# A small gate weight loaded once per row and spread over the partitions by TensorE, in an eight-core gated linear attention block

## The chip, the cores and the metric

One Trainium2 chip, all 8 cores. Every core runs the same program on its own half sequence and its own copies of the weights; nothing is exchanged between cores. The metric is the time of the slowest core in microseconds (us) of device time, as a median over runs. A profile is one profiled execution, and its page shows the slowest core.

## The reference, cut to what matters

```python
x = L0_attn_x                                   # (4, 1024, 256)
x = x + gla(layernorm(x), Wq, Wk, Wv, Wg, gk_w1, gk_w2, gk_b2, g_norm_w, Wo)
x = x + ffn(layernorm(x), U1, V1, b1, U2, V2, b2)

# inside gla: the gate of every token and key column, through a product of rank 16
gk = jax.nn.log_sigmoid(x @ gk_w1 @ gk_w2 + gk_b2) / GATE_NORM    # gk_w1 (256, 16), gk_w2 (16, 256)
Bcum = jnp.cumsum(gk, axis=3)                   # in chunks; scales q and k by exp(+-Bcum)
# then a recurrence over chunks, an RMS norm over each head, a silu gate and the product with Wo
# ffn: x @ U1 @ V1 + b1, gelu, @ U2 @ V2 + b2
```

## The kernel before, in words

**Tiling.** Core c takes 512 tokens (4 tiles of 128) of one of the four sequences as OWN, and the 512 tokens ahead of them, in reverse order, as PRE (zeros for a first half). PRE serves only to build the state at the border. All weights and tokens are float32; products are taken on float32r parts, a rounded part (`_hi`) and its rest (`_lo`), so that most products appear three times.

**The gate weights.** `small` is one DRAM tensor of 128 rows and 323 columns, loaded into the tile `pack` by ScalarE's queue (L324). It holds w1 written twice side by side for each of the two chunks of the 256 inputs (64 columns), w2 repeated for eight groups of 16 partitions (256 columns), the gate's bias (2) and the norm's weight (1). ScalarE copies w1, widened by a broadcast to four groups of 32 columns, into `w1_split` (L392), and w2 into `w2_split` (L393), both rounded to float32r. VectorE then overwrites every second 16 columns of `w1_split` with the rest (L522), and GpSimd every second 32 partitions of `w2_split` with the rest of w2 (L286, two instructions). In this way one product (`gate_low`, L718) gives eight copies of x @ w1, and one more (`gate_z`, L727) contracts over all 128 partitions and so adds up the pairs of parts.

**Queues.** SyncE's queue (SP) loads, in this order: x_pre in four tiles of 128 KB (L220), wk, x_own in two parts, wq, wv, wg, wo, v1, u1, b1, u2, v2, b2 (L223), and stores the result at the end. ScalarE's queue loads `small` alone.

**The order of work.** Every engine follows an order written out by hand.

- TensorE waits for a tile of zeros, makes 20 warm-up products of 128 columns (`warm_up(20)`, L930), waits for the constants of GpSimd, transposes the four normalized tiles of PRE (`transpose_tokens`, L706), then makes one warm-up product, the high product of wk with PRE (L739), `gate_low(PRE)` (L718), more of wk (L739), the transposes of OWN (L706), waits for `w2_lo`, and makes `gate_z(PRE)` (L727). From there the projections, scores, values, output and feed-forward follow each other.
- VectorE takes the moments of the four PRE tiles (L474, L477), two tiles at a time, and then normalizes tiles 0 and 1 (L489), splits w1 (L522), normalizes tiles 2 and 3 (L489), takes the rests of the transposed tiles (L497), the moments of OWN (L474) and the factors `shift` (L483), and the rest of `lowT_pre` (L502).
- ScalarE loads its table, issues the load of `small`, waits for it and makes `w1_split`, `w2_split`, `neg_bias` and `norm_scale` (L392 to L395), waits for wk and rounds it (`wk_hi`, L389), then copies the transposed PRE out of PSUM (L331), normalizes OWN (L336) and copies `lowT_pre` (L340).
- GpSimd sets the constants (L246 to L261; `ident`, a unit matrix, is ready after L254), takes the inverse roots of PRE's variances (L274), then splits w2 (L286), and goes on with OWN (L272, L274).

PSUM has eight banks, and each use has a number written by hand. Warm-up products write bank 7, PRE's keys use banks 3 and 4.

Of the kernel before, what the change touches and what calls it, by code (L numbers as in the profile page):

```python
# [21 lines left out]
ALU = mybir.AluOpType  # L22
ACT = mybir.ActivationFunctionType
F32 = mybir.dt.float32
F32R = mybir.dt.float32r
U32 = mybir.dt.uint32

P = 128
# [6 lines left out]
DK, DV, R = 256, 512, 16  # L35
# [5 lines left out]
KC = D // P  # L41
# [4 lines left out]
LOW = 2 * R  # L46
GROUPS = P // LOW
# [1 line left out]
SCALE = float(dk) ** -0.5  # L49


W1_AT, W2_AT = 0, KC * LOW
ZB_AT = W2_AT + DK
NW_AT = ZB_AT + MC
SMALL = NW_AT + 1


def build(nc, x_own, x_pre, small, wq_d, wk_d, wv_d, wg_d, wo_d, u1_d, v1_d, b1_d, u2_d, v2_d, b2_d, out):
    with ExitStack() as ctx:
        def sb(name, *shape, dtype=F32):  # L60
            return ctx.enter_context(nc.sbuf_tensor(name, list(shape), dtype))
# [5 lines left out]
        def sem(name):  # L67
            return ctx.enter_context(nc.semaphore(name))

        def flat(t):  # L70
            return t.rearrange("p a b -> p (a b)")

        banks = [ctx.enter_context(nc.psum_tensor(f"bank{i}", [P, 512], F32)) for i in range(8)]
# [2 lines left out]


        pack = sb("pack", P, SMALL)
        w1 = pack[:, W1_AT:W2_AT].rearrange("p (k g r) -> p k g r", k=KC, g=1).to_broadcast([P, KC, GROUPS, LOW])
        w2 = pack[:, W2_AT:ZB_AT]  # L80
        gate_bias, norm_w = pack[:, ZB_AT:NW_AT], pack[:, NW_AT:SMALL]

        w1_split, w2_split = sb("w1_split", P, KC, GROUPS, LOW, dtype=F32R), sb("w2_split", P, DK, dtype=F32R)
        raw = {"wk": sb("wk", P, KC, DK), "wq": sb("wq", P, KC, DK), "wv": sb("wv", P, KC, DV), "wg": sb("wg", P, KC, DV),
               "wo": sb("wo", P, HEADS, D)}
        u1, v1, u2, v2 = sb("u1", P, KC, P), sb("v1", P, FC, P), sb("u2", P, FC, RF), sb("v2", P, D)
        raw["v1"] = v1
        b1, one = sb("b1", P, FC, P), sb("one", P, 1)
# [3 lines left out]
        ident, causal, zeros = sb("ident", P, P), sb("causal", P, P), sb("zeros", P, P)  # L92
# [50 lines left out]


        x_in = [[sem(f"x_in_{g}{h}") for h in range(n)] for g, n in zip(BOTH, (2, 4))]
        loads = ("small", "wk", "wq", "wv", "wg", "wo", "u1", "v1", "b1", "u2", "v2", "b2")
        in_of = {n: sem(f"in_{n}") for n in loads}
        hi_of, lo_of = {n: sem(f"hi_{n}") for n in split}, {n: sem(f"lo_{n}") for n in split}
        w1_hi, w1_lo, w2_hi, w2_lo = map(sem, ("w1_hi", "w1_lo", "w2_hi", "w2_lo"))
        wo_scaled, wo_hi, wo_lo, bias_hi, bias_lo, ones_done = map(sem, ("wo_scaled", "wo_hi", "wo_lo", "bias_hi", "bias_lo", "ones_done"))  # L150
        xn_hi, xn_lo, shift_done = sem("xn_hi"), sem("xn_lo"), sem("shift_done")
        consts, filled, zeros_done, probs_zero = map(sem, ("consts", "filled", "zeros_done", "probs_zero"))
# [20 lines left out]
        low2_ps, qT_done, ff_ps, res_done, stored = map(sem, ("low2_ps", "qT_done", "ff_ps", "res_done", "stored"))  # L173


        WARM_BANK = 7
        XT_BANKS = ((5, 6), (0, 1))
        LOW_BANK = (2, 2)
        Z_BANK = ((0, 1), (0, 1))
# [64 lines left out]
        def _(pool):  # L244
# [36 lines left out]
            pool.wait_ge(rstd_done[PRE], 2)  # L281
            pool.wait_ge(xn_done[PRE], NT)
            pool.wait_ge(w2_hi, 1)
            for group in range(1, GROUPS, 2):
                rows = slice(group * LOW, (group + 1) * LOW)
                pool.tensor_tensor(w2_split[rows, :], w2[rows, :], w2_split[rows, :].bitcast(F32), ALU.subtract).then_inc(w2_lo, 1)  # L286
# [35 lines left out]
        def _(act):  # L322
            act.preload_act_table_set("softplus")
            act.dma_start(pack[:, :], small).then_inc(in_of["small"], 16)  # L324

            def take_xT(g):

                for i in range(len(XT_BANKS[g])):
                    act.wait_ge(xT_ps[g], i + 1)
                    normed, t = normed_T(g, i)  # L330
                    act.activation(xT_p[g][0][:, :, t], normed, ACT.Copy).then_inc(xT_hi[g], 1)  # L331
# [57 lines left out]
                act.activation(flat(split[name][0][:, :, :]), flat(raw[name][:, :, :]), ACT.Copy).then_inc(hi_of[name], 1)  # L389

            act.wait_ge(in_of["small"], 16)
            act.activation(w1_split[:, :, :, :], w1, ACT.Copy).then_inc(w1_hi, 1)  # L392
            act.activation(w2_split[:, :], w2, ACT.Copy).then_inc(w2_hi, 1)  # L393
            act.activation(neg_bias[:, :], gate_bias, ACT.Copy, scale=-1.0).then_inc(neg_done, 1)
            act.activation(norm_scale[:, :], norm_w, ACT.Copy, scale=float(dv) ** 0.5).then_inc(norm_scaled, 1)  # L395
            weight_hi("wk")
# [69 lines left out]
        def _(dve):  # L466
# [4 lines left out]
            def norm_moments(g, js):  # L471
                for j in js:
                    dve.wait_ge(x_in[g][j * len(x_in[g]) // NT], 16)
                    dve.bn_stats(stats[g][:, j, :], x[g][:, j, :]).then_inc(stats_done[g], 1)  # L474
                for j in js:
                    dve.wait_ge(stats_done[g], j + 1)
                    dve.bn_aggr(mv[g][:, j, :], stats[g][:, j, :]).then_inc(mv_done[g], 1)  # L477
# [8 lines left out]
            def norm(g, js, n):  # L486
                dve.wait_ge(rstd_done[g], n)
                for j in js:
                    dve.tensor_scalar(xn[g][:, j, :], x[g][:, j, :], mv[g][:, j, 0:1], rstd[g][:, j:j + 1],  # L489
                                      ALU.subtract, ALU.mult).then_inc(xn_done[g], 1)  # L490
# [18 lines left out]
            def scan_cum(m):  # L509
# [3 lines left out]
                for j in range(NT):  # L513
                    g = soft[OWN][:, m, j * P:(j + 1) * P]
                    dve.tensor_tensor_scan(cum[:, m, j, MID + 1:], ones, g[:, MID:], 0.0, ALU.mult, ALU.add).then_inc(cum_done, 1)
                    dve.tensor_tensor_scan(cum[:, m, j, MID - 1::-1], ones, g[:, MID - 1::-1], 0.0, ALU.mult, ALU.subtract).then_inc(cum_done, 1)  # L516

            norm_moments(PRE, (0, 1))
            norm_moments(PRE, (2, 3))
            norm(PRE, (0, 1), 1)  # L520
            dve.wait_ge(w1_hi, 1)
            dve.tensor_tensor(w1_split[:, :, :, R:], w1[:, :, :, R:], w1_split[:, :, :, R:].bitcast(F32), ALU.subtract).then_inc(w1_lo, 1)  # L522
            norm(PRE, (2, 3), 2)
            rest_xT(PRE, (0,))
            norm_moments(OWN, (0, 1))
# [165 lines left out]
        def _(pe):  # L691
            mm = nc.tensor.matmul
# [234 lines left out]
            def warm_up(n):  # L927

                for _ in range(n):
                    mm(banks[WARM_BANK][:, 0:P], zeros[:, :], zeros[:, :], start=True, stop=True)  # L930

            pe.wait_ge(zeros_done, 1)
            warm_up(20)
            pe.wait_ge(consts, 2)
            transpose_tokens(PRE)
            warm_up(1)
# [79 lines left out]
def chunk_rows(w):  # L1016

    w = np.asarray(w)
    return np.ascontiguousarray(w.reshape(-1, P, w.shape[1]).transpose(1, 0, 2))
# [52 lines left out]
```

## Time and profile before

| | us |
|---|---|
| median of 3 runs (lowest to highest) | 78.93 (78.5 to 79.28) |
| the profiled execution, its own time | 79.08 |
| span of its slowest core, core 3 | 77.3 |
| spans of its eight cores | 75.1 to 77.3 |
| PE (TensorE) busy, share of the span | 69.7, 90% |
| DVE (VectorE), ACT (ScalarE), POOL (GpSimd) busy | 48.2, 42.3, 28.3 |
| bytes read from HBM by a core | 4.75 MB |

The span of a core runs from its first to its last instruction; the time of the execution is 1.78 us longer than the longest span. A line like L389 is a line of the kernel. PE is a product, PEld the load of its stationary operand, SPq and ACTq are DMAs that SyncE and ScalarE issue. A float32 product of TensorE stands as two records. Behind a piece of a timeline stands, in brackets, how long the engine was idle before it and what ended that.

### The profile page before, as it was taken

To read this page: it belongs to the slowest core of one execution; us is meant where nothing else is said; L and a number is where in the kernel's file an instruction comes from. 1 tells how busy PE (TensorE), PEld (TensorE's weight loads), DVE (VectorE), ACT (ScalarE), POOL (GpSimd) and SP (SyncE) were. 2 spreads that over 40 slices of the span, in tenths; PEclk is the share of its full clock that TensorE was granted. 3 is DMA by queue.
4 is the path that set the end of the run, shared out by engine and by line. 5 is a ranking of instruction groups with operands and counts; after the bars stand their busy time and mean duration, and the time that the engine had idled before them with its cause. 6 is when DMAs were issued, how large, how long until landed. Compare 5 with 4: busy or idle time off the path is not lost.

```text
span 77.3 us, 1352 instructions; the slowest of 8 cores (75.1 to 77.3 us)
## 1 busy us (share of the span) xinstructions
PE 69.7 (90%) x480; PEld 58.4 (75%) x480; DVE 48.2 (62%) x121; ACT 42.3 (55%) x99; POOL 28.3 (37%) x52
## 2 busy tenths in 40 slices
PE   4999457977999999999999999999999999999940
PEld 4999334736788888798899898788997987677620
DVE  0060669418979999998170889397996894140460
ACT  5040053599738997899860005998429347548000
POOL 5604158766074039920000000887025306920000
PEclk9999999999999999999999999999999999999999
DMA  0856999999700000000000000000000000000043
GB/s 3 232 141 155 269 307 282 335 354 193 176 11 0 8 0 4 4 4 0 0 8 0 0 0 0 0 0 0 8 0 0 0 0 0 0 8 0 0 144 128
DMA packets 3111, 5.37 MB, mean 69 GB/s; under 512 B 352, under 2 KB 1888, under 8 KB 3104
## 3 DMA queue, kind: packets, MB, share of 16 engines
q1 hardware_dynamic: 2960, 5.11, 23.6%
q10 hardware_dynamic: 144, 0.17, 0.7%
q8 instruction: 4, 0.07, 0.3%
q14 instruction: 3, 0.02, 0.1%
HBM read 4.75 MB, written 0.52 MB: 68 GB/s over the span
## 4 chain that ended last, share of the span: by engine, by line
PE 73%; DVE 6%; ACT 2%; POOL 1%; issue 1%; POOLq 0%
PE bank L739 8%; PE bank L696 5%; PE bank L832 5%; PE bank L917 5%; PE bank L698 5%; PE bank L697 5%; PE bank L872 4%; PE bank L790 4%; PE bank L907 3%; PE bank L842 3%; PE bank L808 3%; PE bank L887 3%; PE bank L925 3%; PE bank L859 2%; PE bank L908 2%; PE bank L850 2%
## 5 line engine op out<-in xcount | busy, mean ns | idle before, releaser
L930 PE MATMUL bank<-zeros 128*128 128x128 f32 x42 | 7.8, 369 | 1.1 <-POOL zeros L246 1.1
L930 PEld LDWEIGHTS bank<-zeros 128*128 128x128 f32 x42 | 7.6, 282 | 1.1 <-POOL zeros L246 1.1
L363 ACT ACTIVATE sq<-bank 128x128 f32<-128x128 f32 x16 | 4.2, 292 | 7.5 <-PE bank L842 7.4
L307 POOL TENSOR_TENSOR meansq<-ssq,eps_sum 128x4 f32<-128x4 f32 x4 | 0.8, 202 | 15.5 <-ACT sq L363 15.5
L474 DVE BATCH_NORM_STATS2 stats_pre<-x_pre 128x6 f32<-128x256 f32 x4 | 1.7, 419 | 7.1 <-DMA x_pre<-x_pre_dram 7.1
L619 DVE SCALAR_TENSOR_TENSOR gate<-bank,rrms,gate 128x128 f32<-128x128 f32 x16 | 4.5, 345 | 1.9 <-POOL rrms L309 1.3
L597 DVE COPY_PREDICATED probs<-causal,bank 128x512 f32<-128x512 uint32 x4 | 2.7, 734 | 4.5 <-PE bank L832 2.5
L907 PE MATMUL bank<-lowT_own,v_hi 128*128 128x256 f32 x16 | 4.2, 298 | 0.0
L309 POOL TENSOR_TENSOR rrms<-meansq,neg_half 128x4 f32<-128x4 f32 x4 | 4.0, 1008 | 0.3
L872 PE MATMUL bank<-wo,wg 128*128 128x256 f32 x16 | 4.1, 380 | 0.0
L832 PE MATMUL bank<-vals,probs 128*128 128x128 f32 x32 | 4.1, 281 | 0.0
L832 PEld LDWEIGHTS bank<-vals,probs 128*128 128x128 f32 x32 | 3.7, 191 | 0.3 <-issue 0.3
L297 POOL TENSOR_TENSOR xn_pre_lo<-xn_pre,xn_pre_hi 128x1024 fp32r<-128x1024 f32 x1 | 2.4, 2422 | 4.2 <-DVE cum L516 4.2
L908 PE MATMUL bank<-lowT_pre,v_lo 128*128 128x256 f32 x16 | 3.9, 282 | 0.0
L313 POOL TENSOR_TENSOR var<-mv,eps 128x1 f32<-128x1 f32 x4 | 0.9, 224 | 7.5 <-DVE mv L633 7.5
L363 ACT ACTIVATION_READ_ACCUMULATOR sq<-bank 128x1 f32 x16 | 3.6, 223 | 0.0
L907 PEld LDWEIGHTS bank<-lowT_own,v_hi 128*128 128x128 f32 x16 | 3.0, 189 | 0.7 <-DVE lowT_own L644 0.7
L696 PE MATMUL bank<-wg_hi,xT_own_hi 128*128 128x512 f32 x8 | 3.4, 429 | 0.0
L265 POOL TENSOR_TENSOR wv_lo<-wv,wv_hi 128x1024 fp32r<-128x1024 f32 x1 | 2.4, 2400 | 2.8 <-DVE after L507 2.8
L346 ACT ACTIVATE soft<-bank,neg_bias 128x512 f32<-128x512 f32 x4 | 2.5, 684 | 1.4 <-PE bank L727 1.4
L648 DVE COPY qT<-bank 128x256 f32<-128x256 f32 x2 | 0.8, 425 | 4.0 <-PE bank L917 4.0
L336 ACT ACTIVATE xn_own<-x_own,shift,rstd_own 128x256 f32<-128x256 f32 x4 | 2.2, 594 | 2.0 <-DVE shift L483 1.9
(177 smaller groups left out, 208.5 us busy)
## 6 DMA issues: line engine op xcount, KB each, us to landing
x_pre<-x_pre_dram SPq DMA_DIRECT2D x4, 128.0 KB, 3.6
x_own<-x_own_dram SPq DMA_DIRECT2D x2, 256.0 KB, 7.3
wv<-wv_dram SPq DMA_DIRECT2D x1, 512.0 KB, 8.8
wg<-wg_dram SPq DMA_DIRECT2D x1, 512.0 KB, 10.6
wo<-wo_dram SPq DMA_DIRECT2D x1, 512.0 KB, 10.3
v<-v_dram SPq DMA_DIRECT2D x1, 512.0 KB, 12.4
out<-x_pre SPq DMA_DIRECT2D x4, 128.0 KB, 1.9
wk<-wk_dram SPq DMA_DIRECT2D x1, 256.0 KB, 6.8
```

What stands on the lines that cost most here:

```text
L309: pool.tensor_tensor(rrms[:, j, :], meansq[:, j, :], neg_half[:, :], ALU.pow).then_inc(rrms_done, 1)
L363: s = act.activation(sq[:, hh, e], banks[SCORE_BANK[pair][hh]][:, e], ACT.Square, accum_out=ssq[:, j, 2 * m + hh:2 * m + hh + 1])
L619: yj = dve.scalar_tensor_tensor(out=y[:, j, e], in0=banks[SCORE_BANK[pair][hh]][:, i * dv:(i + 1) * dv], scalar=rrms[:, j, 2 * m + hh:2 * ...
L696: mm(dst, left[0], right[0], start=first, stop=False)
L697: mm(dst, left[0], right[1], start=False, stop=False)
L698: return mm(dst, left[1], right[0], start=False, stop=last)
L739: s = mm(banks[bank[m]][:, :], split[name][w][:, k, m * P:(m + 1) * P], xT_p[g][t][:, k, :], start=(w == t == k == 0), stop=(w == 1 and k ...
L832: s = mm(banks[SCORE_BANK[pair][hh]][:, i * dv:(i + 1) * dv], probs[:, hh, i, :], vals[:, j, h * dv:(h + 1) * dv], start=(i == 0), stop=Fa ...
L872: s = mm(banks[PROJ_BANK[j]][:, 0:D], yT[j][:, h * P:(h + 1) * P], raw["wo"][:, h, :], start=(h == 0), stop=(h == HEADS - 1))
L907: mm(h, split["v1"][0][:, 2 * b + i, :], pT[:, t], start=True, stop=False)
L908: s = mm(h, split["v1"][1][:, 2 * b + i, :], pT_one[:, t], start=False, stop=True)
L930: mm(banks[WARM_BANK][:, 0:P], zeros[:, :], zeros[:, :], start=True, stop=True)
```

## The change

w2 leaves `small` and is a DRAM tensor of its own, of 16 rows and 256 columns. ScalarE's queue loads it right behind `small`, into a tile of 16 partitions. `small` keeps w1 once (32 columns), the bias and the norm's weight: 35 columns instead of 323. VectorE copies the 16 x 16 corner of the unit matrix eight times side by side into `spread`, ahead of its moments. TensorE's 20 warm-up products become 10, then a product of `spread` with the 16 rows of w2 into bank 4 (the eight copies of w2, one below the other), and 8 more. ScalarE copies that bank twice: rounded into `w2_split`, and as it is into the tile `w2`, from which GpSimd takes the rest; GpSimd waits for both. w1 is widened by ScalarE's broadcast to eight groups of 16 columns instead of four of 32, and VectorE splits every second of the eight.

```diff
-W1_AT, W2_AT = 0, KC * LOW
-ZB_AT = W2_AT + DK
+W1_AT = 0
+ZB_AT = KC * R
...
-        w1 = pack[:, W1_AT:W2_AT].rearrange("p (k g r) -> p k g r", k=KC, g=1).to_broadcast([P, KC, GROUPS, LOW])
-        w2 = pack[:, W2_AT:ZB_AT]
+        w1 = pack[:, W1_AT:ZB_AT].rearrange("p (k g r) -> p k g r", k=KC, g=1)
+        w2_rows, w2, spread = sb("w2_rows", R, DK), sb("w2", P, DK), sb("spread", R, P // R, R)
...
-        w1_split, w2_split = sb("w1_split", P, KC, GROUPS, LOW, dtype=F32R), sb("w2_split", P, DK, dtype=F32R)
+        w1_split, w2_split = sb("w1_split", P, KC, 2 * GROUPS, R, dtype=F32R), sb("w2_split", P, DK, dtype=F32R)
...
-        WARM_BANK = 7
+        WARM_BANK, W2_BANK = 7, 4
...
             pool.wait_ge(w2_hi, 1)
+            pool.wait_ge(w2_taken, 1)
...
             act.dma_start(pack[:, :], small).then_inc(in_of["small"], 16)
+            act.dma_start(w2_rows[:, :], w2_d).then_inc(in_of["w2"], 16)
...
             act.wait_ge(in_of["small"], 16)
-            act.activation(w1_split[:, :, :, :], w1, ACT.Copy).then_inc(w1_hi, 1)
-            act.activation(w2_split[:, :], w2, ACT.Copy).then_inc(w2_hi, 1)
+            act.activation(w1_split[:, :, :, :], w1.to_broadcast([P, KC, 2 * GROUPS, R]), ACT.Copy).then_inc(w1_hi, 1)
+            act.wait_ge(w2_ps, 1)
+            act.activation(w2_split[:, :], banks[W2_BANK][:, 0:DK], ACT.Copy).then_inc(w2_hi, 1)
+            act.activation(w2[:, :], banks[W2_BANK][:, 0:DK], ACT.Copy).then_inc(w2_taken, 1)
...
+            dve.wait_ge(consts, 1)
+            dve.tensor_copy(spread[:, :, :], ident[0:R, 0:R].rearrange("p (g r) -> p g r", g=1).to_broadcast([R, P // R, R])).then_inc(spread_done, 1)
             norm_moments(PRE, (0, 1))
...
-            dve.tensor_tensor(w1_split[:, :, :, R:], w1[:, :, :, R:], w1_split[:, :, :, R:].bitcast(F32), ALU.subtract).then_inc(w1_lo, 1)
+            dve.tensor_tensor(w1_split[:, :, 1::2, :], w1.to_broadcast([P, KC, GROUPS, R]), w1_split[:, :, 1::2, :].bitcast(F32), ALU.subtract).then_inc(w1_lo, 1)
...
+            def copies_of_w2():
+
+                pe.wait_ge(spread_done, 1)
+                pe.wait_ge(in_of["w2"], 16)
+                mm(banks[W2_BANK][:, 0:DK], flat(spread[:, :, :]), w2_rows[:, :], start=True, stop=True).then_inc(w2_ps, 1)
+
             pe.wait_ge(zeros_done, 1)
-            warm_up(20)
+            warm_up(10)
+            copies_of_w2()
+            warm_up(8)
```

## Rows read from the trace of the kernel before

**Rows 1.** The cores: span of each and its mean granted clock.

```profile
core 1: 76.6 us, clock 1.000
...
core 3: 77.3 us, clock 1.000
...
core 5: 75.9 us, clock 1.000
core 6: 76.4 us, clock 0.994
```

**Rows 2.** The chain that ended last, core 3: by engine, then pieces (start us, us, what).

```profile
PE 73%; DVE 6%; ACT 2%; POOL 1%; issue 1%; POOLq 0%
...
17.95 0.69 PE bank L727 x2
...
57.56 1.73 PE bank L872 x8
...
72.42 1.94 PE bank L925 x8
```

**Rows 3.** The timeline of core 3 to 17 us: start us, us, engine, line, operation.

```profile
0.83 0.39 ACTq L324 DMA_DIRECT2D pack<-small_dram  x1
...
1.06 7.46 PE L930 MATMUL bank<-zeros 128*128 128x128 f32 x40 [1.06 <-POOL zeros L246]
...
1.67 0.29 POOL L254 TENSOR_SCALAR_AFFINE_SELECT ident<-ident 128x128 f32<-128x128 f32 x1 [0.24 <-POOL one L252]
...
4.19 0.43 DVE L474 BATCH_NORM_STATS2 stats_pre<-x_pre 128x6 f32<-128x256 f32 x1 [4.19 <-DMA x_pre<-x_pre_dram]
4.45 0.42 ACT L392 ACTIVATE w_split<-pack 128x256 fp32r<-128x256 f32 x1 [2.37 <-DMA pack<-small_dram]
...
5.08 0.19 ACT L394 ACTIVATE neg_bias<-pack 128x2 f32<-128x2 f32 x1
...
8.50 0.43 DVE L474 BATCH_NORM_STATS2 stats_pre<-x_pre 128x6 f32<-128x256 f32 x1 [2.60 <-DMA x_pre<-x_pre_dram]
...
9.50 0.63 ACT L389 ACTIVATE wk_hi<-wk 128x512 fp32r<-128x512 f32 x1 [4.14 <-DMA wk<-wk_dram]
...
9.59 0.67 PE L706 MATMUL bank<-ident,xn_pre 128*128 128x128 f32 x4 [1.07 <-DVE xn_pre L489]
9.68 0.28 DVE L522 TENSOR_TENSOR w_split<-pack,w_split 128x128 fp32r<-128x128 f32 x1
...
10.29 0.60 ACT L331 ACTIVATE xT_pre_hi<-bank 128x512 fp32r<-128x512 f32 x1 [0.16 <-PE bank L706]
```

**Rows 4.** The timeline of core 5: the fourth tile of x_pre, and gate_z.

```profile
7.09 0.43 DVE L474 BATCH_NORM_STATS2 stats_pre<-x_pre 128x6 f32<-128x256 f32 x1 [1.29 <-DMA x_pre<-x_pre_dram]
...
16.55 0.69 PE L727 MATMUL bank<-lowT_pre,w_split 128*128 128x512 f32 x2 [0.86 <-DVE lowT_pre L502]
```

**Rows 5.** The timeline of core 6: fourth tile, transposes, gate_z.

```profile
6.17 0.43 DVE L474 BATCH_NORM_STATS2 stats_pre<-x_pre 128x6 f32<-128x256 f32 x1 [0.33 <-DMA x_pre<-x_pre_dram]
...
8.58 1.04 PE L706 MATMUL bank<-ident,xn_pre 128*128 128x128 f32 x8
...
16.59 0.70 PE L727 MATMUL bank<-lowT_pre,w_split 128*128 128x512 f32 x2 [0.86 <-DVE lowT_pre L502]
```

**Rows 6.** The timeline of core 1: wk rounded, and gate_z.

```profile
9.14 0.63 ACT L389 ACTIVATE wk_hi<-wk 128x512 fp32r<-128x512 f32 x1 [3.60 <-DMA wk<-wk_dram]
...
17.03 0.71 PE L727 MATMUL bank<-lowT_pre,w_split 128*128 128x512 f32 x2 [0.86 <-DVE lowT_pre L502]
```

**Rows 7.** DMA of core 3 from 2 to 4 us, then its queues.

```profile
DMA packets 489, 0.48 MB, mean 242 GB/s; under 512 B 49, under 2 KB 489, under 8 KB 489
...
q10 hardware_dynamic: 142, 0.16, 26.2%
```

**Rows 8.** Core 3 by windows of one us: busy (x records) of each engine, clock, DMA share, GB/s.

```profile
4.00:5.00 1.00, 1.00 (x6) 1.00 (x6) 0.48 (x2) 0.55 (x2) 0.00 (x0) 1.00 0.52 131
...
7.00:8.00 1.00, 1.00 (x11) 1.00 (x10) 0.00 (x0) 0.00 (x0) 0.00 (x0) 1.00 0.76 216
```

More of the change, by code:

```diff
@@ L49, with build @@
 SCALE = float(dk) ** -0.5
-W1_AT, W2_AT = 0, KC * LOW
-ZB_AT = W2_AT + DK
+W1_AT = 0
+ZB_AT = KC * R
 NW_AT = ZB_AT + MC
 SMALL = NW_AT + 1
-def build(nc, x_own, x_pre, small, wq_d, wk_d, wv_d, wg_d, wo_d, u1_d, v1_d, b1_d, u2_d, v2_d, b2_d, out):
+def build(nc, x_own, x_pre, small, w2_d, wq_d, wk_d, wv_d, wg_d, wo_d, u1_d, v1_d, b1_d, u2_d, v2_d, b2_d, out):
     with ExitStack() as ctx:
@@ L145, in build @@
         x_in = [[sem(f"x_in_{g}{h}") for h in range(n)] for g, n in zip(BOTH, (2, 4))]
-        loads = ("small", "wk", "wq", "wv", "wg", "wo", "u1", "v1", "b1", "u2", "v2", "b2")
+        loads = ("small", "w2", "wk", "wq", "wv", "wg", "wo", "u1", "v1", "b1", "u2", "v2", "b2")
         in_of = {n: sem(f"in_{n}") for n in loads}
@@ L149, in build @@
         w1_hi, w1_lo, w2_hi, w2_lo = map(sem, ("w1_hi", "w1_lo", "w2_hi", "w2_lo"))
+        w2_ps, w2_taken, spread_done = map(sem, ("w2_ps", "w2_taken", "spread_done"))
         wo_scaled, wo_hi, wo_lo, bias_hi, bias_lo, ones_done = map(sem, ("wo_scaled", "wo_hi", "wo_lo", "bias_hi", "bias_lo", "ones_done"))
@@ L1034 @@
     w1, w2 = np.asarray(L0_attn_gk_w1), np.asarray(L0_attn_gk_w2)
-    small[:, W1_AT:W2_AT] = chunk_rows(np.concatenate([w1, w1], axis=1)).reshape(P, KC * LOW)
-    small[:, W2_AT:ZB_AT] = np.tile(w2, (P // R, 1))
+    small[:, W1_AT:ZB_AT] = chunk_rows(w1).reshape(P, KC * R)
     small[:, ZB_AT:NW_AT] = np.asarray(L0_attn_gk_b2).reshape(MC, P).T
@@ L1043 @@
     shared = {
-        "small": small,
+        "small": small, "w2": w2,
         "wq": chunk_rows(L0_attn_Wq), "wk": chunk_rows(L0_attn_Wk), "wv": chunk_rows(L0_attn_Wv), "wg": chunk_rows(L0_attn_Wg),
```

## The prediction

> **What bounds the kernel now.** I read the view of the cores first: one program, eight spans, 77.3 us on core 3 and down to 75.9 among the rows shown [rows 1]. The metric takes the slowest, so the question is what makes the cores differ. Next the chain that ended last, on core 3: from gate_z at 17.95 us to the last products at 72.42 us it is TensorE nearly without a gap (73% of 77.3 us, which is 56.4, just that stretch) [rows 2], and nothing of that part is touched by the change. So I set the start of gate_z against the span, core by core: 17.95 and 77.3 on core 3, 16.55 and 75.9 on core 5, 17.03 and 76.6 on core 1, 16.59 and 76.4 on core 6 [rows 1, 2, 4, 5, 6]. The difference is 59.35, 59.35, 59.57 and 59.8 us: a constant within 0.5. What a core loses or gains it does ahead of gate_z, and the change lies there.
>
> Then the timelines of the first 18 us, to see what sets gate_z. Three things do, each on other cores:
>
> - A, the fourth tile of x_pre. VectorE takes its moments before it normalizes anything. From that instruction to gate_z it takes 9.45 us on core 3 (8.50 to 17.95) and 9.46 on core 5 (7.09 to 16.55) [rows 2, 3, 4].
> - B, the end of the warm-up. On core 6 the fourth tile is used at 6.17, but the transposes begin at 8.58, without any idle time of TensorE ahead of them; gate_z follows 8.01 us later [rows 5].
> - C, wk. ScalarE rounds it before it copies the transposed tiles out. On core 1 from 9.14 to gate_z at 17.03, 7.89 us [rows 6].
>
> So gate_z = max(A + 9.45, B + 8.01, C + 7.89). On core 3: 8.50 + 9.45 = 17.95, the bound; the warm-up ended at 8.52, so 16.6; wk at 9.50 + 7.89 = 17.39 [rows 3]. The slowest core is bound by the arrival of a transfer, with wk 0.56 us behind it and the warm-up 1.35 us.
>
> **The change part by part.**
>
> 1. The bytes. `small` goes from 128 rows of 1292 B to 128 rows of 140 B, w2 adds 16 rows of 1 KB: 161.5 - 17.5 - 16 = 128 KB fewer (131,000 B). They go ahead of the tiles of x_pre, on another queue but in the same time: from 2 to 4 us queue 10 moved 142 packets, 26.2% of the time of 16 engines, 0.262 x 32 us / 142 = 59 ns each [rows 7]. How much earlier does the fourth tile land? At the mean rate of those two microseconds, 242 GB/s [rows 7], 131 KB take 0.54 us. At the rate of core 3 from 4 to 5 us, 131 GB/s [rows 8], they would take 1.0 us; that is the upper end. The lower end is 0 or slightly below: if a packet costs what it cost before whatever its size, 128 packets stay and 16 are added (16 x 59 ns over 16 engines, 0.06 us lost). I take 0.54, since the bytes that go are moved in that stretch and not later. wk, behind x_pre in the queue, comes as much earlier, and so does everything after it.
>
>  The Trainium skill, in "DMA: Bandwidth & Descriptors", Specifications, puts the smallest transfer at line rate at 512 B and says that below it a DMA engine reads, modifies and writes. It speaks against the 140 B rows; no row of this profile has such loads in number, and it is weighed as a rival below.
>
> 2. TensorE ahead of the transposes. Off: 2 warm-up products of 128 columns. On: one float32 product of 256 columns. Four products of 256 columns of the output take 1.73 us, 0.43 each [rows 2], and at that pace one of 128 columns is 0.22. The 20 warm-ups took 7.46 us, 0.37 each [rows 3]: most ran at half the pace (6 records in the window from 4 to 5 us, 11 in that from 7 to 8, at a granted clock of 1.00 in both [rows 8]). At either pace one product of 256 columns costs what two of 128 cost, so the sum is 0, and B stays at 8.5 on the late cores. Ends: a stationary operand of 16 rows may save up to nothing or the price of a load beside the products, two waits may cost 0.1. I take 0, with -0.1 and +0.1 as ends.
>
> 3. The wait for w2 on TensorE. Behind it in TensorE's order stand 8 warm-ups and the transposes. Ten warm-ups at the slow pace (0.43) end at 1.06 + 4.3 = 5.3 us. The load is issued at 0.83 + 0.39 = 1.22; the old pack, ten times the bytes, was issued at 0.83 and in use at 4.45 [rows 3]. So w2 lies ready by 4.4 or earlier, 0.9 us before it is wanted: cost 0. If the cover is gone, each microsecond of lateness moves B by one; A leaves it about 0.8 us of room on core 3, and none on core 6.
>
> 4. `spread` on VectorE: one copy of 16 x 128, waiting for the unit matrix, ahead of the first moments. Nearest row: the split of w1, 128 x 128, 0.28 us; the unit matrix is ready at 1.67 + 0.29 = 1.96, and VectorE stands idle until the first tile at 4.19 [rows 3]. Cost 0; uncovered 0.1 to 0.3.
>
> 5. ScalarE. Before: w1, w2, bias, norm weight, 2 x 0.42 + 2 x 0.19 = 1.2 us from 4.45 [rows 3]. Now the second waits for the product: 1.06 + 10 x 0.43 + 0.85 = 6.2 at the slow pace, then two copies out of PSUM, each between 0.42 and 0.60 (the ends are the copy of 256 columns from SBUF and that of 512 from PSUM [rows 3]), and two of 0.19: done at 7.4 to 7.8. Behind it stands wk's rounding, which waits for its transfer until 9.50 and 9.14 on the cores shown [rows 3, 6]; less the 0.54, that is 8.6 at the earliest of the two. Hidden. If wk landed at 7 us, the cost would be 0.4 to 0.8 against C alone, and 7.8 + 7.89 = 15.7 is still below B (16.5). 0.
>
> 6. The splits. VectorE's takes the same 128 columns (0.28), GpSimd's the same two instructions, behind a wait for all four normalized tiles, which the last transposes wait for too (on core 6 these run from 8.58 [rows 5]); the tile `w2` is ready by 7.8. 0 either way.
>
> **The sum.** On core 3: A = 8.50 - 0.54 + 9.45 = 17.41; B = 8.52 + 0.1 + 8.01 = 16.6; C = 9.50 - 0.54 + 7.89 = 16.85. gate_z at 17.41 instead of 17.95, the whole 0.54, since nothing else becomes late. Span 77.3 - 0.54 = 76.8; the other cores are below (core 6, held by the warm-up, stays at 76.4). The profiled execution would take 79.08 - 0.54 = 78.54. It stands 0.15 above the median of 78.93, so the median becomes 78.93 - 0.54 = 78.4, 0.7% less. What is late next is B, and it is near: whatever the transfers do, core 6 gives 76.4 + 1.78 = 78.2, and a core with the difference of 59.35 gives 16.6 + 59.35 + 1.78 = 77.7.
>
> **The rivals.**
>
> - The late tail goes. The fourth tile was used at 6.17 on core 6 and at 8.50 on core 3, though issued alike; between them core 3's DMA engines stood at a share of 0.52 with 131 GB/s [rows 3, 5, 8]. If a tile that comes 0.5 us earlier gets in ahead of that trough, A falls by up to 2.3 us and B holds every core. Time 77.7 to 78.2, say 78.0. For it: the change takes 128 of the 673 KB that `small` and x_pre have together, a fifth of what must be in before the trough. Against it: the trough may belong to slow engines, not to an hour, and then it moves along.
> - The loads cost by the packet. 128 + 16 packets at 59 ns each instead of 142 or so: A moves by -0.06 us at most, and the time is 79.0. For it: the trough shows engines that don't lack bytes to move but wait. Against it: nothing in the rows says that a packet of 140 B takes the time of one of 1292 B. By the rule of the Trainium skill cited above small rows would lose part of their gain to the read-modify-write, and this rival would be its outcome.
> - w2 is late, the one that ends slower. TensorE stands at the product, 8 warm-ups and the product still to come. With these at the fast pace they take 0.43 + 8 x 0.22 = 2.2 us, at the slow one 0.85 + 8 x 0.43 = 4.3. The transposes would have to begin after 17.95 - 8.01 = 9.94 to lose against before, so w2 would have to land after 7.7, or after 5.6 if the idle time keeps the pace low. Landing at 6.6 with the slow pace gives B = 10.9 and 79.9 us. Against it: on core 3 the first tile and the old pack, issued at about the same time, are in use at 4.19 and 4.45 [rows 3]. The fourth tile differs by 2.3 us between cores, though, and the slowest core counts.
>
> **How the numbers follow.** Forecast (the bytes at their rate) 0.45, the late tail goes 0.25, by the packet 0.22, w2 late 0.08. A measurement of this kernel tells about 1% from no change: faster begins below 78.14, slower above 79.72. Of the tail case 0.2 lies below 78.14, of the forecast 0.12 (a rate near 131 GB/s): 0.32. Slower is most of the last rival: 0.07. The rest, 0.61, is within 1%. The range: down to 77.7, the floor that the warm-up sets, up to 79.2, the packet case and a little of the spread of the runs (78.5 to 79.28).
>
> **What would show it.** Right: bytes read 0.13 MB fewer; from the fourth tile to gate_z still 9.45 us where that binds; the fourth tile of the slowest core used near 8.0 and not 8.5; the warm-up with the product ending at 8.5 on late cores; no idle time of TensorE at the product; wk's rounding still waiting for its transfer. Tail case: all cores with the fourth tile before 7 and transposes without idle time ahead of them. Packet case: fourth tile and wk unmoved. Wrong: idle time of TensorE before the product, ScalarE's two copies ending after wk has landed, or a span that no longer is gate_z plus 59.4.

## The result and the profile after

| | before | after |
|---|---|---|
| median of 12 runs each, same chips (lowest to highest) | 78.99 (78.45 to 80.35) | 79.53 (79.28 to 80.12) |
| ratio, 95% interval | | 1.0074 (1.0047 to 1.0100) |
| the profiled execution, its own time | 79.08 | 79.85 |
| span of the slowest core | 77.3, core 3 | 78.1, core 2 |
| bytes read from HBM by a core | 4.75 MB | 4.62 MB |

The change makes the kernel 0.5 us slower. The forecast was 0.5 us faster, 78.4, with a range up to 79.2. The bytes went as said, and yet the end came later. The ratios leave out the slowest executions of each kernel, most of them with a lower granted clock on some core, so a ratio can differ a little from that of the medians. The cores of after, as [rows 1]:

```profile
core 0: 75.5 us, clock 1.000
core 1: 75.8 us, clock 1.000
core 2: 78.1 us, clock 1.000
core 3: 78.0 us, clock 1.000
...
core 7: 75.9 us, clock 1.000
```

Two cores stand apart. Cores 4 to 6 took 75.9 to 76.1, so six of eight are between 75.5 and 76.1, where before they spread from 75.1 to 77.3. The slow two are not the tail of a spread: something happened to them and not to the others. Over all executions of after, 12 of 12 had at least one core at 77.6 or more (25 of 96 cores); of the 65 executions of before whose cores are on record, 18 had (20 of 520 cores). The mean granted clock separates them further: 22 of the 25 read 0.99 or more, and 3 of the 20.

The chain that ended last, core 2, as [rows 2]:

```profile
PE 85%; DVE 6%; ACT 3%; POOL 1%; issue 1%; POOLq 0%
...
1.06 4.64 PE bank L937 x20
5.70 1.15 PE bank L943 x2
6.84 3.71 PE bank L937 x16
...
18.40 0.70 PE bank L734 x2
```

TensorE's share rose from 73% to 85%, and the chain no longer begins at a transfer: it runs through the warm-up itself. From gate_z (L734) to the end it is 78.1 - 18.40 = 59.7 us, the constant of before. So the loss is ahead of gate_z again. The timeline of core 2, as [rows 3]:

```profile
1.06 4.64 PE L937 MATMUL bank<-zeros 128*128 128x128 f32 x20 [1.06 <-POOL zeros L247]
...
1.99 1.26 DVE L524 COPY spread<-ident 16x128 f32<-16x128 f32 x1 [1.99 <-POOL ident L255]
...
5.63 1.22 PE L943 MATMUL bank<-w_rows,spread 16*128 16x256 f32 x2
...
6.78 3.78 PE L937 MATMUL bank<-zeros 128*128 128x128 f32 x16
...
6.88 0.38 ACT L397 ACTIVATE w_split<-bank 128x256 fp32r<-128x256 f32 x1 [2.96 <-PE bank L943]
...
7.28 0.43 DVE L479 BATCH_NORM_STATS2 stats_pre<-x_pre 128x6 f32<-128x256 f32 x1 [1.17 <-DMA x_pre<-x_pre_dram]
...
7.97 0.63 ACT L392 ACTIVATE wk_hi<-wk 128x512 fp32r<-128x512 f32 x1 [0.24 <-DMA wk<-wk_dram]
...
10.35 1.08 PE L713 MATMUL bank<-ident,xn_pre 128*128 128x128 f32 x8
...
18.40 0.70 PE L734 MATMUL bank<-lowT_pre,w_split 128*128 128x512 f32 x2 [0.86 <-DVE lowT_pre L507]
```

And the same rows of core 0, which was not slow:

```profile
5.51 0.69 PE L943 MATMUL bank<-w_rows,spread 16*128 16x256 f32 x2
...
6.13 2.05 PE L937 MATMUL bank<-zeros 128*128 128x128 f32 x16
...
8.02 1.41 PE L713 MATMUL bank<-ident,xn_pre 128*128 128x128 f32 x8
...
16.03 0.70 PE L734 MATMUL bank<-lowT_pre,w_split 128*128 128x512 f32 x2 [0.86 <-DVE lowT_pre L507]
```

The eight warm-ups behind the product took 3.78 us on core 2 and 2.05 on core 0. No wait stands in brackets at either, and the fourth tile (7.28) and wk (7.97) are early on core 2: with them gate_z would be at 7.28 + 9.45 = 16.73. It came at 10.35 + 8.05 = 18.40, so the transposes set it, 1.67 us later. Core 3 shows the same (transposes 10.35, gate_z 18.53). The windows from 7 to 8 us, core 2 and then core 0 (the columns are those of [rows 8]), say what the difference is:

```profile
7.00:8.00 1.00, 1.00 (x5) 1.00 (x6) 0.72 (x4) 0.76 (x5) 0.00 (x1) 1.00 1.12 262
```

```profile
7.00:8.00 1.00, 1.00 (x11) 1.00 (x10) 0.60 (x3) 0.17 (x2) 0.92 (x2) 1.00 1.01 174
```

Both are busy all the time, one with 5 records in the microsecond and one with 11, all of one shape. In before, [rows 8] had shown that change within one core: 6 records from 4 to 5 us, 11 from 7 to 8. Of the two levels of TensorE's clock, 1.2 and 2.4 GHz, core 2 was still at the lower one. The granted clock reads 1.00 in both windows, so here the level is read from the pace of equal records. Core 2 kept the low pace until its transposes began; core 0 had left it by 6.13, and until then each record takes twice as long.

The small load, as [rows 7]: DMA of core 3 from 2 to 4 us.

```profile
DMA packets 660, 0.48 MB, mean 240 GB/s; under 512 B 209, under 2 KB 660, under 8 KB 660
...
q10 hardware_dynamic: 176, 0.03, 8.8%
```

0.088 x 32 us / 176 = 16 ns a packet, against 59 ns before. The first transfers moved as wanted: over the eight cores the fourth tile is used at 6.47 us in the mean (7.06 before) and at 7.28 at the latest (8.50), wk at 7.92 (8.42) and 8.66 (9.50).

### The profile page after: what moved, and what is told of

Its sections match the earlier page's. It is cut to its first block, busy times and chain, and to the rows that moved or that the text cites. A ratio compares the mean times of both kernels' runs of the same rounds, so it can differ in the third digit from the quotient of the medians.

```text
span 78.1 us, 1353 instructions; the slowest of 8 cores (75.5 to 78.1 us)
## 1 busy us (share of the span) xinstructions
PE 71.5 (92%) x478; PEld 59.6 (76%) x478; DVE 49.6 (63%) x122; ACT 42.6 (54%) x100; POOL 28.2 (36%) x52
## 3 DMA queue, kind: packets, MB, share of 16 engines
HBM read 4.62 MB, written 0.52 MB: 66 GB/s over the span
## 4 chain that ended last, share of the span: by engine, by line
PE 85%; DVE 6%; ACT 3%; POOL 1%; issue 1%; POOLq 0%
PE bank L937 11%; PE bank L746 8%; PE bank L703 5%; PE bank L839 5%; PE bank L924 5%; PE bank L704 5%; PE bank L705 5%; PE bank L879 4%; PE bank L797 4%; PE bank L914 3%; PE bank L849 3%; PE bank L815 3%; PE bank L894 3%; PE bank L932 2%; PE bank L866 2%; PE bank L915 2%
## 5 line engine op out<-in xcount | busy, mean ns | idle before, releaser
L937 PE MATMUL bank<-zeros 128*128 128x128 f32 x38 | 8.8, 422 | 1.1 <-POOL zeros L247 1.1
L937 PEld LDWEIGHTS bank<-zeros 128*128 128x128 f32 x38 | 8.1, 324 | 1.7 <-POOL zeros L247 1.1
```

## The experiments

The theory: the product, put into the stretch ahead of the change of pace, keeps some cores at the low pace. Its rival: the loss comes with something else of the change, the wait for w2, the transfers, the copies. Once the rival had fallen, the theory itself had two forms to be told apart. By the rows: the product occupies 16 of the array's 128 rows, and such work does not count in full toward the change of pace. By the gap: the product brings short standstills, and these put the change off. "At half pace" below means what core 2 shows above; where there are only times, late cores are counted: 77.6 us or more at a mean granted clock of 0.99 or more, 22 of 96 in after and 3 of 520 in before. A core at 77.6 or more with a lower clock need not be one at half pace: core 0 of experiment 2 took 77.9 at 0.975, with its warm-ups at the high pace.

**1. No product, 20 warm-ups in a row.** Built on after. ScalarE's two copies read zeros, so the kernel leaves out w2 and its result is not the block's; the wait for w2 moves behind the warm-ups.

```diff
-            act.wait_ge(w2_ps, 1)
-            act.activation(w2_split[:, :], banks[W2_BANK][:, 0:DK], ACT.Copy)...
...
+            act.wait_ge(zeros_done, 1)
+            act.activation(w2_split[:, :]..., zeros[:, :]..., ACT.Copy)...
...
-            warm_up(10)
-            copies_of_w2()
-            warm_up(8)
+            warm_up(20)
+            pe.wait_ge(in_of["w2"], 16)
```

> The changed kernel's loads and copies with 20 warm-ups in one row and no product of w2 (w2_split and w2 come from zeros, so the gate's product contributes nothing; same instructions otherwise). Theory P (the product in the middle of the warm-up takes the change of pace from some cores, the loads alone gain): no core's warm-up ends after 8.7 us, no core has gate_z after 17.3, slowest span 76.8 or less, time 78.2 to 78.5, ratio to before 0.989 to 0.995. Rival D (the small rows or the new order of the transfers are what costs): as slow as the changed kernel, 79.3 to 79.7, ratio 1.005 to 1.01, with TensorE's warm-up at its old length.

Measured: 77.98 (4 runs) against 78.98 for before, ratio 0.9861 (0.9793 to 0.9930); 0 of 32 cores at 77.6 or more. Core 2:

```profile
1.06 7.57 PE L937 MATMUL bank<-zeros 128*128 128x128 f32 x40 [1.06 <-POOL zeros L247]
```

The transposes begin at 8.46 behind it. What follows: without the product the change gains, by 0.5 to 1.6 us as the interval has it (78.2 to 78.5 were expected, so it is more than expected), and the product takes it all and 0.5 us more. The wait for w2 in the middle of the warm-up went with the product, so this run does not part the two; the next one does.

**2. 16 rows in the kernel before.** Nothing of the change but a product of that shape, on zeros, with no transfer to wait for. It needs a wider tile of zeros, which GpSimd clears first, so that the warm-up begins at 1.31 us instead of 1.06:

```diff
+            pool.memset(many_zeros[:, :], 0.0).then_inc(zeros_done, 1)
...
-            pe.wait_ge(zeros_done, 1)
-            warm_up(20)
+            pe.wait_ge(zeros_done, 2)
+            warm_up(10)
+            mm(banks[WARM_BANK][:, 0:2 * P], zeros[0:R, :], many_zeros[0:R, :], start=True, stop=True)
+            warm_up(8)
```

> The kernel before, with its old load, and only its warm-up changed: 10 warm-ups, one product of 16 rows of zeros by 256 columns with no wait for anything, 8 warm-ups. Theory R (a product with 16 of 128 rows occupied counts too little for the change of pace): one or two of eight cores keep the half pace to over 9.8 us and the slowest span is 77.7 to 78.3, time 79.4 to 79.9, ratio 1.005 to 1.01. Theory G (the standstill at the waits and at the unhidden load of the weights does it, not the rows): the standstill is smaller without waits, all warm-ups end by 8.6, time as before, 78.9, ratio 1.00.

Measured: 79.71, 79.69, 78.11 and 79.84 us, three at the level of after and one at that of before; a ratio of such a mixture says nothing, and none is given. In the profiled execution cores 2 and 5 are at half pace. Core 2:

```profile
5.88 1.22 PE L936 MATMUL bank<-many_zeros,zeros 16*128 16x256 f32 x2
7.02 3.68 PE L932 MATMUL bank<-zeros 128*128 128x128 f32 x16
...
10.54 1.04 PE L708 MATMUL bank<-ident,xn_pre 128*128 128x128 f32 x8
```

The same signature as in after, 0.2 us later as the warm-up begins 0.25 us later, without w2, its wait or the smaller load. The rival falls; the product alone is enough. In this kernel the warm-ups behind the product begin at 5.85 to 6.90 us on the six cores that were not hit, and at 7.02 and 7.03 on the two that were: hit are those where the product ran at the low pace to its end.

**3. The same product over 128 rows.** Of after: `w2_rows` and `spread` over 128 partitions, zero beyond row 16, so that the sum is the same. Place and waits stay.

```diff
-        w2_rows, w2, spread = sb("w2_rows", R, DK), sb("w2", P, DK), sb("spread", R, P // R, R)
+        w2_rows, w2, spread = sb("w2_rows", P, DK), sb("w2", P, DK), sb("spread", P, P // R, R)
...
+            pool.memset(w2_rows[:, :], 0.0).then_inc(w2_zero, 1)
+            pool.memset(spread[:, :, :], 0.0).then_inc(w2_zero, 1)
```

> The changed kernel with its product over all 128 rows (w2_rows and spread are zero beyond row 16), waits and place as in the change. Theory R: the full pace comes on every core by 7.6 us, warm-ups end by 8.7, and the smaller load shows: time 78.2 to 78.6, ratio 0.989 to 0.996. Theory G: the waits are still there, so some cores still stay at half pace to over 9.8 us: 79.3 to 79.7, ratio 1.004 to 1.01.

Measured: 78.44 (10 runs), ratio 0.9935 (0.9887 to 0.9984); no core at half pace in the profiled execution, in 1 of 10 executions one core at 79.1 (clock 0.976), of which there is no profile. Core 4, the last to end its warm-up:

```profile
5.49 1.06 PE L947 MATMUL bank<-w_rows,spread 128*128 128x256 f32 x2
6.34 2.27 PE L941 MATMUL bank<-zeros 128*128 128x128 f32 x16
...
8.45 0.60 PE L717 MATMUL bank<-ident,xn_pre 128*128 128x128 f32 x4
```

From the product's start to the next warm-up 6.34 - 5.49 = 0.85 us, about two warm-ups at the low pace (ten of them took 4.43). On core 2 of after the product was ready to begin at 5.49 too, began at 5.63 and was followed at 6.78: 1.29 us. So 16 rows bring two things, emptier rows and 0.44 us of standstill on a core at the low pace. The loads of the stationary operand on core 2 of after, from 5 to 7.3 us, show where it lies:

```profile
5.62 0.50 PEld L943 LDWEIGHTS bank<-w_rows,spread 16*128 16x128 f32 x2 [0.22 <-issue]
...
6.77 0.71 PEld L937 LDWEIGHTS bank<-zeros 128*128 128x128 f32 x3 [0.65 <-issue]
```

The load of the next operand begins at 6.77, with the product's end, instead of running beside it. This is why the gap needed an experiment of its own.

**4. A standstill alone.** Before, with the ten and ten warm-ups parted by a wait for three memsets of GpSimd; in a second kernel for four.

```diff
+            for idle in (hidden1[:, 0:4, :], hidden1[:, 4:8, :], x2nT[:, :, :]):
+                pool.memset(idle, 0.0).then_inc(pause_over, 1)
...
-            warm_up(20)
+            warm_up(10)
+            pe.wait_ge(pause_over, 3)
+            warm_up(10)
```

> The kernel before with its 20 warm-ups cut in half by a pause and no other product: TensorE waits after the tenth until about 6.0 us (GpSimd clears three unused tiles first), on cores at half pace 0.5 to 0.6 us of standstill, as long as what stands around the product of 16 rows. Theory G (the standstill alone): one to three cores of eight stay at half pace beyond 9.8 us, slowest span 77.7 to 78.4, time 79.4 to 79.9. Theory R (the 16 of 128 rows while the product runs are what is missing, the standstill alone is not enough): all cores change pace by 8.0 us, time 79.0 to 79.4 (warm-ups end 0.5 us later, at 9.1, and the fourth tile still binds the slowest core).

> As the variant with a pause, the pause longer by one more clearing: TensorE starts again at about 6.15 us, 0.65 us of standstill on cores at half pace, as much as around the product of 16 rows altogether. Theory G: now one to three cores stay at half pace to over 9.8 us in most executions, time 79.4 to 79.9. Theory R: no core does, all change by 8 us, time 79.0 to 79.4.

Measured: 78.82 (10 runs), ratio 0.9994 (0.9963 to 1.0025), and 79.22 against 79.26 (10 runs, one of them at 85.97 with two cores at a clock of 0.861), ratio 1.0000 (0.9963 to 1.0037). The first standstill came out at 0.40 us (5.49 to 5.89), shorter than the 0.5 to 0.6 expected, hence the second. Core 1 of the longer one:

```profile
1.06 4.64 PE L932 MATMUL bank<-zeros 128*128 128x128 f32 x20 [1.06 <-POOL zeros L246]
...
6.14 2.97 PE L932 MATMUL bank<-zeros 128*128 128x128 f32 x20 [0.44 <-POOL qT L263]
...
8.94 1.04 PE L708 MATMUL bank<-ident,xn_pre 128*128 128x128 f32 x8
```

TensorE stood from 5.49 (where the eleventh warm-up would have begun) to 6.14, 0.65 us, more than the 0.44 of after; the ten warm-ups behind it took 2.97 us, where ten at the low pace take 4.64. All eight cores had changed pace by 8 us, in both kernels. Six cores, three in each, came out of the standstill still at the low pace (their ten warm-ups took 2.77 to 3.13 us, against 2.50 on the others), and all six changed within 2 us. Late cores by the count: 0 of 80 and 3 of 80; of the three, the one with a profile (77.6, core 4) had changed pace by 7 us and used its fourth tile at 8.81. The gap by itself falls, at both lengths.

**5. More and fewer empty rows.** In before, 64 rows instead of 16 (as experiment 2, with `0:4 * R` in both operands), and 16 rows by 512 columns between 9 and 7 warm-ups, where the clearing of the zeros puts the start at 1.52 us:

```diff
-            warm_up(20)
+            warm_up(9)
+            mm(banks[WARM_BANK][:, 0:4 * P], zeros[0:R, :], many_zeros[0:R, :], start=True, stop=True)
+            warm_up(7)
```

> The kernel before with 10 warm-ups, a product of 64 rows of zeros by 256 columns with no wait, 8 warm-ups: the middle dose between 16 rows (79.7) and none (78.98). If the number of rows counts in proportion, fewer cores than with 16 rows stay at half pace, none in most executions: 78.8 to 79.3. If what counts is that the shape of the stationary operand changes and its load stands open (theory G again), the standstill stays at 0.5 us, and it is 79.4 to 79.9 as with 16.

> The double dose: in the kernel before, 9 warm-ups, one product of 16 rows of zeros by 512 columns (as long as 4 warm-ups, where the variant with 256 columns had 2), 7 warm-ups; no waits. The standstill before and behind it stays as it was, the time with 16 rows doubles. Theory R: more cores stay at half pace, in the profile 3 to 5 of 8, and every execution has one; time 79.6 to 80.2. Theory G: no more than with 256 columns, one or two of 8, and one execution in four without any.

Measured with 64 rows: 6 of 10 executions at 79.77 to 80.38 us (9 of 80 cores at 77.6 or more, 5 of them at a clock of 0.99 or more), 4 at 78.14 to 78.71, against 78.90 before; its ratio, 0.9976 (0.9929 to 1.0022), counts the lower group alone and is not used. Its profiled execution was of the lower group. With 16 x 512: 80.22 (4 runs) against 79.26 for before, ratio 1.0157 (1.0107 to 1.0207), 4 of 4 executions, 13 of 32 cores; in the profile cores 0, 1 and 2 at half pace. Core 0:

```profile
5.67 2.07 PE L936 MATMUL bank<-many_zeros,zeros 16*128 16x512 f32 x2
7.67 3.36 PE L932 MATMUL bank<-zeros 128*128 128x128 f32 x14
```

The share of late cores goes with the empty work: 13 of 32 cores (16 rows, 512 columns), 4 of 32 and in after 22 of 96 (16 rows, 256), 5 of 80 (64 rows, 256), 0 of 160 with 128 rows (experiments 3 and 7). That is the order that the theory of the rows asks for. Its time for 64 rows, 78.8 to 79.3, was missed all the same: six executions lie where the theory of the gap had put them, 79.4 to 79.9, or above. In two of the six only cores at a clock of 0.956 or 0.957 were that late, and half pace itself was not seen with 64 rows, so this run is the weak one of the row.

**6. The place.** The product of 16 rows behind 18 warm-ups in before; and, in after, behind the transposes of PRE, with the copies of ScalarE and the split of GpSimd moved behind it and the warm-up bank as its target.

```diff
...
-            warm_up(20)
+            warm_up(18)
+            mm(banks[WARM_BANK][:, 0:2 * P], zeros[0:R, :], many_zeros[0:R, :], start=True, stop=True)
```

```diff
-            warm_up(10)
-            copies_of_w2()
-            warm_up(8)
+            warm_up(20)
             pe.wait_ge(consts, 2)
             transpose_tokens(PRE)
-            warm_up(1)
+            copies_of_w2()
```

> The kernel before with 18 warm-ups and then the product of 16 rows of zeros, no wait: same work as the variant with the product in the middle, only its place moved. Theory P (the product costs because it falls into the stretch ahead of the change of pace): the change has come by 7.7 us on every core, the product runs at full pace, time as before, 78.8 to 79.2, no transposes after 9.0 us for its sake. If the product costs wherever it stands, 79.4 or more.

> The whole computation, with 20 warm-ups in one row and the product of w2 behind PRE's transposes, where TensorE waits anyway; ScalarE's two copies behind the transposed tiles, GpSimd's split of w2 behind OWN's inverse roots. Theory P: the gain of the loads without the loss of pace, like the kernel without the product: slowest gate_z by 17.3, time 78.1 to 78.6, ratio 0.988 to 0.996. If GpSimd's later split delays the rest of wk (needed 0.7 us after gate_z begins) there is a standstill of up to 0.5 us behind gate_z, and 78.6 to 79.0. Rival D: 79.3 or more.

Measured: 78.92 (10 runs), ratio 1.0015 (0.9980 to 1.0051); and 78.31 (10 runs), ratio 0.9951 (0.9910 to 0.9993). Late cores: 0 of 80 and 1 of 80. In the first the product stands at 7.2 to 8.3 us, behind the change of pace. Core 0, where it is latest:

```profile
8.30 0.69 PE L936 MATMUL bank<-many_zeros,zeros 16*128 16x256 f32 x2
8.92 1.09 PE L708 MATMUL bank<-ident,xn_pre 128*128 128x128 f32 x8
```

Behind the change of pace 16 rows cost 0.62 us instead of 0.43, and nothing after them. In the second, core 3, a new wait appears, since GpSimd's later split pushes wk's rest back:

```profile
10.60 0.69 PE L943 MATMUL bank<-w_rows,spread 16*128 16x256 f32 x2
...
16.03 1.27 POOL L266 TENSOR_TENSOR wk_lo<-wk,wk_hi 128x512 fp32r<-128x512 f32 x1
...
17.35 0.76 PEld L746 LDWEIGHTS bank<-xT_pre_hi,wk_lo 128*128 128x128 f32 x4 [0.25 <-POOL wk_lo L266]
```

It costs 0.25 us there, and the version is still faster than before.

**7. 128 rows, with cheaper side work.** Experiment 3 (the diff is against it), but VectorE clears `w2_rows`, and ScalarE makes `spread` over all 128 rows in one copy of the unit matrix's first 16 columns, so nothing need be cleared for it.

```diff
+            act.wait_ge(consts, 1)
+            act.activation(spread[:, :, :], ident[:, 0:R].rearrange("p (g r) -> p g r", g=1).to_broadcast([P, P // R, R]), ACT.Copy).then_inc(spread_done, 1)
...
-            dve.tensor_copy(spread[0:R, :, :], ...)
+            dve.memset(w2_rows[:, :], 0.0).then_inc(w2_zero, 1)
```

> The changed kernel with its product over 128 rows: spread is 16 columns of the whole unit matrix eight times, copied by ScalarE while it waits for its first load, and VectorE clears the rest of w2's tile. Same place of the product. Theory P: the loads' gain without the loss: no core at half pace after 7.7 us, slowest gate_z 16.8 to 17.5, time 77.9 to 78.5, ratio to before 0.987 to 0.994, and VectorE takes the first tile up to 0.2 us earlier than in the changed kernel. Rival: as the changed kernel, 79.3 or more.

Measured: 78.26 (10 runs), ratio 0.9916 (0.9879 to 0.9954), 0 of 80 cores at 77.6 or more. Its slowest core, and the rows of that core:

```profile
core 3: 76.4 us, clock 1.000
```

```profile
2.10 0.31 ACT L330 ACTIVATE spread<-ident 128x128 f32<-128x128 f32 x1
...
3.22 0.43 DVE L482 BATCH_NORM_STATS2 stats_pre<-x_pre 128x6 f32<-128x256 f32 x1 [2.02 <-DMA x_pre<-x_pre_dram]
...
5.49 1.06 PE L945 MATMUL bank<-w_rows,spread 128*128 128x256 f32 x2
6.34 2.07 PE L939 MATMUL bank<-zeros 128*128 128x128 f32 x16
```

It is faster than before by 0.64 us (78.26 against 78.90), and than after by about 1.2, though those two were not run side by side (ratios of 0.9916 and 1.0074 to before): the change's own gain with the product's rows filled.

## Why the prediction was wrong

**The step that failed is 2**, TensorE ahead of the transposes: "At either pace one product of 256 columns costs what two of 128 cost, so the sum is 0, and B stays at 8.5", with ends of -0.1 and +0.1. B became 10.35 on the slow cores. Two things were missing. The smaller one is the product itself: 1.29 us instead of 0.85 on a core at the low pace, because the loads of the stationary operand no longer ran beside a product (experiment 3). The larger is that the warm-up was counted as time and not by what it is for. The two windows of [rows 8] stand on either side of the change of pace, and step 2 used both, but took it as fixed. The product went exactly into the stretch ahead of it, and the warm-ups behind it took 3.78 us instead of 2.05 where the change was missed. 10.35 + 8.05 + 59.70 + 1.75 = 79.85, the profiled execution.

That emptier rows put the change off is shown by taking them away (experiments 3 and 7) and by adding them to before (2 and 5); that it matters only ahead of the change, by experiment 6. The profiles say it core by core. Seven cores were at the low pace to the end of a product of 16 rows (cores 2 and 3 of after, 2 and 5 of experiment 2, 0, 1 and 2 of the 16 x 512), and all seven stayed there to about 10.2 us or longer: their transposes begin at 10.35 to 10.82. Six cores were at the low pace to the end of the product of 128 rows (cores 4 and 7 of experiment 3, 1 to 4 of experiment 7: 0.85 us each), and six to the end of a standstill; none of these twelve stayed. The Trainium skill, in "TensorE: Matmul & The Clock Gate", Part 1, says that the default state is throttled and that activity releases the throttle. The cores above agree, with the pace doubling while the warm-up ran; and products with 16 of 128 rows occupied, busy in the trace all the same, did not serve as that activity in full.

**Step 1 and the forecast's term.** 0.54 us were expected for the bytes. The fourth tile came 0.59 us earlier in the mean, wk 0.50, and the version that keeps the gain without the loss is 0.64 us faster than before (experiment 7). The term was right in place and size, and would have given 78.4 where 78.26 was measured. The span less the start of gate_z held on all cores of after, 59.35 to 60.02. Two small slips changed nothing: 8.52 + 8.01 is 16.5 and not 16.6, and the 142 packets of [rows 7] are not all rows of `small`, which has 128.

**Steps 3, 4, 5 and 6.** w2 was there in time: no idle time of TensorE ahead of the product that a transfer ended. VectorE's copy took 1.26 us, not 0.1 to 0.3; it ended at 3.25, and where VectorE is free, in experiment 7, the first tile is used at 3.17 to 3.45, so it cost at most a tenth or two on a core whose tile was early, and nothing where the fourth tile or the warm-up decided. ScalarE's copies took 0.38 each. On core 2 they left 0.24 us before wk, and on core 3 wk had already landed (rounded at 7.76 without a wait), which the prediction named as a sign of being wrong; 7.76 + 7.89 = 15.65, far ahead of gate_z, so it cost nothing. The product's end was later (6.88 against 6.2) and wk earlier than the 8.6 that step 5 used. The splits cost nothing.

**The rivals.** By the packet is false: 59 ns fell to 16. The bytes fell further, though, from 0.16 MB to 34 KB (17.5 and 16 KB), so queue 10 moved about 19 B in each ns of engine time before and 12 after. At 19 its 34 KB would have taken 1.8 us of engine time instead of 2.8, and the difference, over 16 engines, is an estimated 0.06 us, beside the 0.54 gained. The Trainium skill, in "DMA: Bandwidth & Descriptors", Specifications, says that transfers under 512 B do not reach line rate. The trace agrees in direction, and the price here is small. The late tail went in this profile (7.28 at the latest instead of 8.50), but not for good: core 4 of experiment 1 used its fourth tile at 8.10 (gate_z at 17.55), close to the 8.0 of the forecast. Without the half pace the six other cores reached 76.1, and the floor of 77.7 to 78.2 that this rival named is about where experiments 1 and 7 lie. The rival that ended slower, w2 late, had the place and the price nearly right (B = 10.9, 79.9 us; measured 10.35 and 79.53) but the wrong trigger: it needed idle time from a late transfer to keep the pace low, and so had a chance of 0.08. That its numbers came near is luck. The trigger was in the product itself, and a late core came with it in 12 of 12 executions.

**What stays open.** With 16 and with 64 rows the empty rows and the short standstill come together. Standstills alone of 0.40 and 0.65 us do nothing, so they are not the cause by themselves; whether they add to it was not told apart. Which cores are hit goes with the pace during the product (experiment 2), but what sets the hour of the change on a core is not shown. The one core at 79.1 of experiment 3 has no profile. Half pace with 64 rows rests on times alone.

## What to carry to other kernels

Work that replaces warm-up products must do their job, not only take their time: fill all 128 rows of the array, with zeros if need be, or put the small product behind the change of pace. On eight cores a loss that one core in four met was met by 12 of 12 executions, since the slowest core counts. And read the level of TensorE's clock from the pace of equal records in windows as well as from the clock's column.

## What the runs showed of the hardware

- A product of 16 rows that a core ran at the low level to its end kept it there to about 10.2 us or longer (transposes from 10.35 to 10.82), on 7 of 7 such cores in three profiles; one of 128 rows did so on 0 of 6.
- Late cores (77.6 us or more at a clock of 0.99 or more): 13 of 32 with 16 rows x 512 columns, 22 of 96 in after and 4 of 32 with 16 x 256, 5 of 80 with 64 x 256, 0 of 160 with 128 x 256, 3 of 520 in before.
- A standstill of 0.40 or 0.65 us at the same place did nothing (ratios 0.9994 and 1.0000; 0 of 6 cores that were still at the low level at its end).
- The product of 16 rows and 256 columns took 1.29 us at the low pace and 0.62 at the high one, that of 128 rows 0.85 at the low pace.
- Queue 10 took 59 ns a packet with rows of 1292 B and 16 ns with rows of mostly 140 B, which is about 19 and 12 B in each ns of engine time (estimates from [rows 7] and the row of after).
- The granted clock read 1.00 in a window with 5 records and in one with 11 of the same shape.
- A copy of 16 x 128 took VectorE 1.26 us while GpSimd cleared 128 x 1024 (0.95 us from 2.23); ScalarE made the copy of 128 x 128 in 0.31. That the clearing is what slowed it was not tried.
